# A wait for one tile's two gathers ahead of the next tile's, in a transformer block with a routed mixture of experts

**Profiler page.** The page is one execution under the profiler, slowest core; times in us unless marked ns, Lnnn a source line. Parts: engine busy times, 40 slices in busy tenths (PEclk is TensorE's granted clock), DMA queues, the critical chain, the costliest instruction groups (busy, mean ns, idle before and its releaser), DMA issues.

```text
span 1537.3 us, 33115 instructions
## 1 busy us (share of the span) xinstructions
PE 1420.3 (92%) x11166; PEld 779.4 (51%) x11166; DVE 1167.0 (76%) x2632; ACT 1019.6 (66%) x1742; POOL 720.5 (47%) x654
## 2 busy tenths in 40 slices
PE   7888999999999999999999999999899899987776
PEld 4433444444444445555555544455455565655555
DVE  7775788888888887776766788777977677754677
ACT  1465766676767666777777676767587677786434
POOL 1433363736455444552524344534656453465441
PEclk8899999999999999999999999999999999999899
DMA  7436344433343434554555434344577667579542
GB/s 204 145 95 191 101 129 121 122 107 122 113 131 119 128 106 121 188 175 149 177 166 171 151 114 133 116 154 155 184 216 232 191 216 230 184 230 299 189 141 82
DMA packets 176390, 242.00 MB, mean 157 GB/s; under 512 B 58024, under 2 KB 94975, under 8 KB 176223
## 3 DMA queue, kind: packets, MB, share of 16 engines
q1 hardware_dynamic: 145786, 181.18, 38.8%
q0 software_dynamic: 10752, 29.37, 6.0%
q10 hardware_dynamic: 19684, 29.33, 5.5%
HBM read 152.53 MB, written 91.44 MB: 159 GB/s over the span
## 4 chain that ended last, share of the span: by engine, by line
PE 61%; DVE 19%; SPq 6%; DMA 6%; issue 4%; ACT 3%; POOL 1%; DVEq 0%; ACTq 0%; POOLq 0%
PE pS L661 18%; PE pV L710 12%; DVE negm L965 6%; PE pG L734 6%; PE pG L756 4%; PE pG L743 3%; PE pG L837 3%; PE pG L845 3%; PE pS L667 3%; PE pG L829 2%; DVE x L1272 1%; PE pG L805 1%; PE pT L688 1%; ACT x L1461 1%; DVE bs L1240 1%
## 5 line engine op out<-in xcount | busy, mean ns | idle before, releaser
L965 DVE TENSOR_REDUCE negm<-pS 128x1 f32<-128x512 f32 x1024 | 657.2, 683 | 233.4 <-PE pS L667 227.0
L1417 ACT ACTIVATE ee<-pT,slp 128x512 f32<-128x512 f32 x1024 | 647.4, 684 | 209.2 <-PE pT L688 206.1
L661 PE MATMUL pS<-ka,qa 62*128 62x512 f32 x1024 | 469.8, 494 | 48.9 <-DVE negm L965 39.7
L682 PE MATMUL pT<-qa,ka 64*128 64x512 f32 x1024 | 468.0, 492 | 1.9 <-ACT ee L1417 1.9
L661 PEld LDWEIGHTS pS<-ka,qa 62*128 62x128 f32 x1024 | 192.5, 188 | 304.2 <-issue 289.1
L710 PE MATMUL pV<-ee,vv 128*32 128x512 f32 (+1 forms) x2048 | 281.0, 621 | 0.0
L667 PE MATMUL pS<-mAB,tri 64*128 64x64 bf16 x2048 | 238.9, 198 | 0.0
L688 PE MATMUL pT<-mAB,tri 64*128 64x64 bf16 x2048 | 235.8, 196 | 0.0
L1604 POOL TENSOR_TENSOR raw<-raw,rope 128x512 f32<-128x512 f32 x61 | 78.1, 1280 | 291.0 <-DVE sh L1005 290.9
L682 PEld LDWEIGHTS pT<-qa,ka 64*128 64x128 f32 x1024 | 190.7, 186 | 8.1 <-issue 7.1
L667 PEld LDWEIGHTS pS<-mAB,tri 64*128 64x128 bf16 x2048 | 117.1, 97 | 131.3 <-issue 101.0
(11 more groups left out here) (203 smaller groups left out, 2197.9 us busy)
## 6 DMA issues: line engine op xcount, KB each, us to landing
d_part<-parts SPq DMA_DIRECT2D x63, 512.0 KB, 2.9
qa<-d_part SPq DMA_DIRECT2D x378, 64.0 KB
wb<-in_wb SPq DMA_DIRECT2D x77, 256.5 KB
xg<-d_x SPq DMA_DIRECT2D x77, 256.0 KB, 2.9
d_y<-yb ACTq DMA_DIRECT2D x77, 256.0 KB, 3.3
ka<-d_part SPq DMA_DIRECT2D x128, 128.0 KB
xT<-in_xT SPq DMA_DIRECT2D x16, 512.0 KB, 3.9
ka<-d_part SPq DMA_DIRECT2D x128, 64.0 KB
```

Source lines behind the costliest of these rows:

```text
L661: e.matmul(pS[:, k, :], qa[g % 4][r, i, t * 128:t * 128 + 128].bitcast(F32R), ka[g % 4][r, i, :].bitcast(F32R), start=True, stop=False)
L682: e.matmul(pT[:, k, :], ka[g % 4][r, i, kt * 128:kt * 128 + 128].bitcast(F32R), qa[g % 4][r, i, :].bitcast(F32R), start=True, stop=False)
L965: e.tensor_reduce(negm[:, g % 2, j, t + k:t + k + 1], pS[:, k, :], AX, ALU.max, negate=True).then_inc(s_max, 1)
L1417: e.activation(ee[:, k, d % 7, :], pT[:, k, :], ACT.Exp, scale=slp[:, 6, h:h + 1]).then_inc(s_exp, 1)
```

**Starting point.**

| What | Before |
|---|---|
| Time, median of 3 (lowest to highest) | 1548.87 us (1548.04 to 1550.25) |
| Profiled execution: its time, its span | 1539.11 us, 1537.3 us |
| Mean granted TensorE clock | 0.977 |
| PE (TensorE) busy | 1420.3 us, 92% |
| DVE (VectorE) busy | 1167.0 us, 76% |
| ACT (ScalarE) busy | 1019.6 us, 66% |
| POOL (GpSimd) busy | 720.5 us, 47% |
| Chain that ended last, by engine | PE 61%, DVE 19%, DMA queue of SyncE 6%, DMA 6%, issue 4%, ACT 3%, POOL 1% |

**Computes.**

```python
x = _layernorm(x + attention(x))
shared = silu(x @ sW1 + sb1) @ sW2 + sb2
activation = sqrt(softplus(x @ routing_W.T + expert_bias))
top_vals, top_idx = top_k(activation, 2)
combine = sum(one_hot(top_idx, 8) * top_vals[..., None], axis=-2)
hdn = silu(einsum('nd,edh->enh', x, rW1) + rb1[:, None, :])
y = einsum('enh,ehd->end', hdn, rW2) + rb2[:, None, :]
x = _layernorm(x + shared + einsum('ne,end->nd', combine, y))
```

**Patch.** Ahead of the two gathers of a tile, GpSimd now waits until both gathers of the tile before have landed, on the semaphore of that tile's buffer. The waits that were there stay, and so do the gathers, their order and their buffers.

```diff
+        last_gather = []
+
         def gather(b, t):
 
             g, k = GROUP_OF[b], 4 * b + t
...
             i, held = gathered(k)
+            if last_gather:
+                before_, landed = gathered(last_gather[0])
+                e.wait_ge(gg_in[before_], 32 * landed)
+            last_gather[:] = [k]
             if k >= FIRST_LATE + NGL:
                 e.wait_ge(s_add, k - NGL + 1)
```

**Estimate beforehand.** In the last 100 us a nearly gapless chain through VectorE, TensorE and ScalarE bounds the kernel, fed by GpSimd's small operations behind gathers. Terms of 5, 3 and 1 us sum to about 9, taken as 8: 1557 us, range 1550.5 to 1565.

**Effect.** New time over old: 1.0328, so slower.

| What | Before | After |
|---|---|---|
| Time, median (lowest to highest) | 1547.30 us of 10 runs (1541.49 to 1552.47) | 1597.82 us of 9 runs (1590.02 to 1600.64) |
| Ratio, with its 95% interval | | 1.0328 (1.0305 to 1.0352) |
| Profiled execution: its time, its span | 1539.11 us, 1537.3 us | 1595.41 us, 1593.6 us |
| PE, DVE, ACT, POOL busy | 1420.3, 1167.0, 1019.6, 720.5 us | 1442.9, 1168.8, 1022.1, 720.6 us |
| Mean granted TensorE clock | 0.977 | 0.955 |

A forecast was written before the change was run, and what follows sets the result against it.

The forecast's parts named there:

- What bounds the kernel, and that nothing is removed: Whole kernel: TensorE and VectorE bound it until the last attention block, GpSimd has room; no work removed, only waits added.
- The price of a wait: Each tile's gathers: 1.35 us plus a 3.9 us median landing, about 5.2 us in place of 2.7, 2.5 us more.
- Most data have slack, since up to nine tiles are fetched ahead: Gathered rows: mostly fetched early enough, so only the operations behind the gathers count; no us given to late rows.
- In attention most pairs stand alone, and I count nothing: Attention: most pairs of gathers have no other pair close by, so no loss is counted there.
- The first place: Dense experts, `rs` at 1447.95 and 1452.63 us behind gathers: ScalarE's activation moves about 6 us, 5 counted on the chain.
- The second place: The pow behind tiles 49 to 52, at 1486.89 us: moves 7.5 us, VectorE has 4.3 us of slack, 3 us added.
- the last `rs`: The `rs` behind the last three tiles: may add 1 us.
- The strongest way to no slowdown: Lone gathers land near 2.7 us, waits shrink to about 1.3 us, slack absorbs the rest: 1550 us; within 0.2%: chance 0.15.

**Why the prediction was wrong, though its mechanism was found.**

The main cause of the 50 us: GpSimd's program is one order, and each of the new waits (43 that stopped it, 144 us in all) holds up all that stands behind it. Held up are the next tiles' gathers, for whose rows VectorE then waits, and the small operations of the two normalizations (`rs`, `off`) and of the routing (`place`), for which ScalarE and VectorE wait. In the first 12 tiles, where 18.0 of 49.6 us were lost, it was the rows: VectorE's waits for them grew from 1.3 to 18.5 us. From tile 24 on, where 29.3 us were lost, it was mostly the small operations: the waits for `off` and `place` grew from 12.2 to 45.5 us, those for rows from 0 to 8.1 us.

Runs show that this is the cause and not a companion. With VectorE's adds reading a constant tile, so that no gathered row could come too late, the added waits still cost 40.5 us (1584.84 against 1544.34). And with the wait kept from tile 25 on, which costs 2.1%, taking it away ahead of 12 tiles that have such operations close behind them left 0.6%, and ahead of 12 other tiles 1.6%. Part of the loss comes through TensorE's clock: from tile 24 to the end of the attention its granted clock fell from 0.96 to 0.84 and it was busy for 7.6 us more. Without the wait ahead of those 12 tiles the clock of that stretch was 0.96 again and nothing was lost there, so the lower clock follows the late operations.

- **What bounds the kernel, and that nothing is removed**: right that no work was added. POOL is busy for 720.6 us after and 720.5 before. That GpSimd has room until the attention is done was wrong, as the fourth point tells.
- **The price of a wait, 2.5 us for a tile (5.2 in place of 2.7)**: too small. A tile whose successor waited took 5.8 us in the median. The term that was mis-sized is the time behind the second issue: the prediction had the median landing of 3.9 us there; in the kernel after it was 3.5 us for these gathers, and the next gather started 0.85 us behind the landing, 4.3 us after the issue.
- **"Most data have slack, since up to nine tiles are fetched ahead"**: wrong for the first 24 tiles, whose ring has 3 buffers. VectorE wanted the rows of tiles 0 to 3 only 6 to 8 us after the second gather's issue in the kernel before; afterwards it stood idle for gathered rows 15 times, 29.5 us in all.
- **"In attention most pairs stand alone, and I count nothing"**: the step that failed most. The stretches ahead of the dense part lost 18.0 (tiles 0 to 11), 2.3 (to tile 23) and 13.7 us (tiles 24 to 41, where the attention ends), 34.0 of 49.6 us. The gathers of a sequence do not stand alone: in the kernel before, the first three tiles of the second sequence are issued 2.6 us apart. All instants that the prediction rests on lie after 1439 us, and the 350 us of gathers before that were taken on trust. With the wait for tiles 1 to 23 alone the kernel was 1.05% slower, where this step had it unchanged.
- **The first place, 5 us on the chain behind tiles 42 to 44**: the mechanism was right and the size too small. `rs` behind these tiles moved from 1447.95 to 1498.46 us, 9.8 us more than the 40.7 us lost by then, and the stretch of tiles 42 to 48 lost 9.9 us. The two waits that the prediction counted are 5.3 of the 9.8 us. The other 4.5 us it left out: the waits of tiles 38 to 41 ran on, so that tile 42's own gather waited 1.26 us and was 4.5 us late.
- **The second place, 3 us from `place`, and 1 us from the last `rs`**: `place` moved by 59.2 us, 8.6 more than the 50.6 lost by then (7.5 forecast), VectorE waited 7.0 us for it, and the stretch from tile 49 to the end lost 5.7 us, where 4 were forecast. That nearness is partly luck, as each wait was dearer than forecast and a stretch is known to about 3 us.
- **The strongest way to no slowdown, landings of 2.7 us and waits of 1.3 us**: did not come. The median landing was 3.3 us, and POOL stood for 3.2 us in the median of the 43 waits.

The Trainium skill, "DMA: Bandwidth & Descriptors", section "Anatomy of one DMA — SWDGE (gpsimd) path", fits a DMA issued by GpSimd with 2.0 us plus its bytes over 436 thousand bytes per us, mostly the latency of completion; for a gather of 131 kB that is 2.3 us, an estimate from that page. This trace has 2.7 us at least and 3.3 us in the median, so the measurement stands above it, but agrees that the time is latency and not transfer: the kernel before issued a gather each 1.25 us and overlapped these latencies, and the change lays them end to end. The same section says that a wait on a semaphore for a DMA is held by the issuing engine's sequencer, not by the DMA engines; the 4.42 us for which POOL stood in front of one gather, with its next operation behind it, agree.

What stays open: how much of the 18 us of the first 12 tiles late rows would cost alone. With the rows made constant 12.4 us of it remained, through the late `rs`, but the two overlap, and no run delayed the rows alone. Open is also how many of the 49.6 us are TensorE's lower clock, as no run changed the clock alone.

**What to carry to other kernels.**

A wait on an engine is paid by whatever stands behind it in that engine's order, so before adding one, list the small operations behind it, and by how much each is early for the engine that reads it; a total of idle time on the engine says nothing on that. Waiting for a DMA's landing right behind its issue turned an issue interval of 1.25 us into one of 4.3 us here; let several be in flight, or place such a wait where no one else's input is queued behind it. And read every stretch in which the changed line runs, not the last one only: two thirds of this loss lay in the part that was left out. What a late input costs is not only the wait: TensorE came back from it at a lower clock.

**What the runs showed that was not expected.**

- The two halves of the change add up to the whole within the noise (1.05% and 2.11%, each to 0.5%, beside 3.28%), although every later wait could have been hidden by the delay of an earlier one.
- Gathers got faster one pair at a time, but only from 3.9 to 3.3 us in the median, with the same least time of 2.7 us; and in the first three sequences the time from a second issue to the next tile was often over 5 us (1107.02 to 1112.40), where at the end it was near 4 (1534.54 to 1538.40). Times over 6 us stand among tiles 32 to 46 too, one of 8.5 (1434.18 to 1442.70). The DMA engines' busy share was 0.60 in tiles 0 to 11, 0.70 in tiles 24 to 41 and 0.34 at the end; whether that makes the difference was not tested.
- The mean granted TensorE clock fell from 0.977 to 0.955, most of all where TensorE had to wait for late small operations: from 0.96 to 0.84 in tiles 24 to 41 and from 0.95 to 0.85 in tiles 42 to 48. Right behind an idle time of 4.41 us it stood at its 1.2 GHz level, and four matmuls took 1.09 us in place of 0.63.
